# An attention and feed-forward kernel: score units in threes, another order of fills, v one image ahead, relu copies on ScalarE

### What is the reference?

```python
h = concatenate([tok_ref(x), txt], axis=1)            # 32 x 333 x 256
h = h + attn_ref(layernorm(h), W_qkv, b_qkv, W_out, b_out)
h = h + ffn_ref(layernorm(h), fast_b, w_fc, w_proj, u, v, gate)

# attention, 16 heads of 16
scores = einsum('bhqd,bhkd->bhqk', q, k) / sqrt(Hd)
probs = softmax(scores + bias, axis=-1)               # bias: -slope(h) * |query - key|
out = einsum('bhqk,bhkd->bhqd', probs, v)
# feed-forward
h = bitlinear(x, w_fc) + gate * (x @ v.T @ fast_b.T @ u.T)
r = maximum(h, 0.0)
return bitlinear(r * r, w_proj)
```

### What was edited?

The three score units of a step now stand in a row, and the step's general fills follow them. The fills are put into other steps and another order. v01 and v2 are computed for the next image, into v_next, and a DMA copies v_next to v_sb, from which the products pv read; the copy waits for pv3 of the image before. The relu copies of all eight ffn fills are made by ScalarE, where VectorE made four. Images are loaded apart from text, and earlier; their differences, absolute values, sums and clipping stand earlier in the order of GpSimd and ScalarE. In the queue of SyncE the loads of the first group of q_aug and k_aug stand ahead of those of mt2 and h_old. VectorE's layer norms and normalizations stand in one piece per step, where a normalization had been spread over the three units.

```diff
 GENERAL = {
-    0: ([("y2", "late")], [("pv3", "prev")], [("v01", "own")]),
-    1: ([("v2", "own")], [("xt0", "next")], [("xt1", "next")]),
-    2: ([("otok3", "prev")], [("mt1", "own")], [("qk0", "next")]),
-    3: ([("ont1", "prev")], [("qk1", "next")], []),
-    4: ([("proj0", "prev")], [("proj1", "prev")], []),
-    5: ([("pv0", "own")], [("mt2", "own")], [("qk2", "next")]),
-    6: ([("otok0", "own")], [("qk3", "next")], [("x2t0", "prev")]),
-    7: ([("x2t1", "prev")], [], []),
-    8: ([("ffn0", "prev")], [("ffn1", "prev")], [("ffn2", "prev")]),
-    9: ([("pv1", "own")], [("mt3", "own")], [("ffn3", "prev")]),
-    10: ([("otok1", "own")], [("ffn4", "prev")], []),
-    11: ([("ont0", "own")], [("ffn5", "prev")], [("ffn6", "prev")]),
-    12: ([("ffn7", "prev")], [], []),
-    13: ([("pv2", "own")], [("mt0", "next")], []),
-    14: ([("otok2", "own")], [("y0", "prev")], []),
-    15: ([], [("y1", "prev")], []),
+    0: [("xt0", "next"), ("pv3", "prev"), ("y2", "late")],
+    1: [("xt1", "next"), ("otok3", "prev")],
+    2: [("mt1", "own"), ("qk0", "next"), ("ont1", "prev")],
+    3: [("qk1", "next"), ("proj0", "prev")],
+    4: [("proj1", "prev"), ("qk2", "next")],
+    5: [("pv0", "own"), ("mt2", "own")],
+    6: [("x2t0", "prev"), ("qk3", "next")],
+    7: [("x2t1", "prev"), ("v01", "next"), ("otok0", "own")],
+    8: [("ffn0", "prev"), ("ffn1", "prev")],
+    9: [("pv1", "own"), ("ffn2", "prev"), ("mt3", "own")],
+    10: [("otok1", "own"), ("ffn3", "prev"), ("v2", "next")],
+    11: [("ffn4", "prev"), ("ffn5", "prev")],
+    12: [("ffn6", "prev"), ("ffn7", "prev")],
+    13: [("ont0", "own"), ("pv2", "own"), ("mt0", "next")],
+    14: [("otok2", "own"), ("y0", "prev")],
+    15: [("y1", "prev")],
 }
 WEIGHTS = {0: ["low_bv"], 1: ["low01"], 2: ["low23"], 3: ["low45"], 4: ["low67"],
            6: ["w1t0"], 7: ["w1t1"], 8: ["w1t2"], 9: ["w1t3"], 11: ["scale2"],
            14: ["w2t0", "w2t1"], 15: ["w2t2", "w2t3"]}
-SQUARE_AT = {(8, 2): 0, (10, 0): 2, (11, 2): 4, (12, 1): 6}
-ROUND_AT = {(9, 0): 0, (10, 1): 2, (12, 0): 4, (12, 2): 6}
-USES = [use for s in range(STEPS)
-        for use in [u for after in GENERAL[s] for u in after] + [(name, "weights") for name in WEIGHTS.get(s, ())]]
+SQUARE_STEPS = {9: 0, 11: 2, 12: 4, 13: 6}
...
                 nxt = it + 1
                 if has("own", it):
                     load_max("mt1", 1, it)
+                    step_taken(sp, "v2", it, back=1)
+                    if has("prev", it):
+                        take_wait(sp, "pv3", it)
+                    sp.dma_start(v_sb[:, :, :, :], v_next[:, :, :, :]).then_inc(v_loaded, 16)
+                if has("load", it):
+                    wait_alone(sp, tokens_ready, it + 2)
+                    load_images(it + 2)
                 if has("late", it):
                     wait_alone(sp, y_summed, it - 1)
                     sp.dma_start(out[it - 2, 0:2 * P, :].rearrange("(t p) d -> p t d", p=P),
                                  y_sb[:, 0:2, :]).then_inc(stored, 16)
                     sp.dma_start(out[it - 2, 2 * P:S, :], y_sb[0:TXT, 2, :]).then_inc(stored, 16)
+                if has("next", it):
+                    if has("own", it):
+                        scores_done(sp, it, 0)
+                    for part, ready in enumerate((high_ready, middle_ready, low_part_ready)):
+                        wait_alone(sp, ready, 2 * nxt + 1)
+                        load_aug(0, part)
                 if has("own", it):
+                    load_max("mt2", 2, it)
                     wait_alone(sp, h_bias_ready, it + 1)
                     if has("prev", it):
@@ -401,26 +419,14 @@
                     sp.dma_start(h_old[:, :, :], h_bias[:, :, :]).then_inc(h_old_loaded, 16)
                 if has("next", it):
                     if has("own", it):
-                        scores_done(sp, it, 0)
-                    wait_alone(sp, high_ready, 2 * nxt + 1)
-                    load_aug(0, 0)
-                    wait_alone(sp, middle_ready, 2 * nxt + 1)
-                    load_aug(0, 1)
-                if has("own", it):
-                    load_max("mt2", 2, it)
-                if has("next", it):
-                    wait_alone(sp, low_part_ready, 2 * nxt + 1)
-                    load_aug(0, 2)
-                if has("load", it):
-                    wait_alone(sp, xn_ready, it + 2)
-                    wait_alone(sp, h_bias_ready, it + 2)
-                    load_tokens(it + 2)
-                if has("next", it):
-                    if has("own", it):
                         scores_done(sp, it, 1)
                     for part in range(3):
                         load_aug(1, part)
+                if has("load", it):
+                    wait_alone(sp, xn_ready, it + 2)
+                    wait_alone(sp, h_bias_ready, it + 2)
+                    load_text(it + 2)
                 if has("own", it):
                     load_max("mt3", 3, it)
                 if has("next", it):
@@ -436,7 +442,8 @@
                         load_aug(3, part)
...
             def differences(n):
-                wait_alone(pool, tokens_loaded, n * 80 + 80)
+                wait_alone(pool, images_loaded, n * 64 + 64)
                 pool.tensor_tensor(edges[:, 0, :, :], imgA[:, :, 0:IMG], imgB[:, :, 1:IMG + 1], ALU.subtract)
                 pool.tensor_tensor(edges[:, 1, :, :], imgB[:, :, 0:IMG], imgA[:, :, 1:IMG + 1],
                                    ALU.subtract).then_inc(edges_ready, 1)
-            def image_tokens(n):
+            def sum_edges(n):
                 wait_alone(pool, edges_abs, n + 1)
                 pool.tensor_tensor(edges[:, 0, :, :], edges[:, 0, :, :], edges[:, 1, :, :],
                                    ALU.add).then_inc(edges_sum, 1)
+            def image_tokens(n):
                 wait_alone(pool, edges_sum, n + 1)
                 pool.tensor_scalar(h_new[:, 0:2, :], edges[:, 0, :, :], 0.0, 1.0, ALU.max,
                                    ALU.min).then_inc(tokens_ready, 1)
...
                     low_part(nxt, 0)
+                if has("load", it):
+                    differences(it + 2)
+                if has("next", it):
                     if has("own", it):
                         wait_alone(pool, h_old_loaded, it * 16 + 16)
@@ -520,23 +533,19 @@
                                        bias_bc[:, 1:2, :].to_broadcast([P, NT, D]),
                                        ALU.add).then_inc(h_bias_ready, 1)
                     rest(nxt, 1)
+                if has("load", it):
+                    sum_edges(it + 2)
+                    image_tokens(it + 2)
                 if has("next", it):
                     low_part(nxt, 1)
                 if has("prev", it):
-                    low_squares(it, 0)
-                if has("load", it):
-                    differences(it + 2)
-                if has("prev", it):
-                    low_squares(it, 2)
-                if has("load", it):
-                    image_tokens(it + 2)
-                if has("prev", it):
-                    low_squares(it, 4)
-                    low_squares(it, 6)
+                    for m in (0, 2, 4, 6):
+                        low_squares(it, m)
                 if has("load", it):
                     make_rstd(0, it + 2)
...
-                if kind == "ffn" and n % 2 == 0:
+                if kind == "ffn":
...
-                    for i, (what, t, k) in enumerate(UNITS[second]):
+                    for what, t, k in UNITS[second]:
                         if what == "exp" and (got := exp_of(it, p)):
                             exps(*got, t, k, second)
-                        for name, part in GENERAL[s][i]:
-                            if has(part, it):
-                                take_general(name, it)
-                        if (s, i) in SQUARE_AT and has("prev", it):
-                            square(it, SQUARE_AT[s, i])
-                        if (s, i) == (10, 2) and has("load", it):
-                            abs_edges(it + 2)
+                    if s in SQUARE_STEPS and has("prev", it):
+                        square(it, SQUARE_STEPS[s])
+                    for name, part in GENERAL[s]:
+                        if has(part, it):
+                            take_general(name, it)
+                    if s == 8 and has("load", it):
+                        abs_edges(it + 2)
...
             def take_v(name, it, t, n):
+                if has("own", it):
+                    wait_alone(dve, v_loaded, it * 16 + 16)
                 take(name, it, lambda ps: dve.tensor_tensor(
-                    v_sb[:, t:t + n, :, 0:HD],
+                    v_next[:, t:t + n, :, 0:HD],
                     ps[:, 0:n * D].rearrange("p (t h c) -> p t h c", t=n, h=H),
                     bias_bc[:, 0, :].rearrange("p (t h c) -> p t h c", t=1, h=H).to_broadcast([P, n, H, HD]),
                     ALU.add))
...
-                if kind == "ffn" and n % 2:
```

(137 more changed lines are left out.)

### What does the profiler show before the change?

How to read it: one execution, slowest core, us unless ns; L and a number is a source line. 1 busy time by engine, 2 the same in 40 slices (tenths; PEclk the granted TensorE clock), 3 DMA queues, 4 the chain that set the end, 5 groups by cost and what they waited for, 6 DMA issues and landing times.

```text
span 2085.2 us, 51263 instructions
## 1 busy us (share of the span) xinstructions
PE 1823.4 (87%) x15606; PEld 1406.9 (67%) x15606; DVE 1417.6 (68%) x2988; ACT 1014.2 (49%) x2401; POOL 755.4 (36%) x594
## 2 busy tenths in 40 slices
PE   1579989998898999989998999999988989998995
PEld 1347767766676776667776767677676767766775
DVE  3767776677677667767767776776776676677652
ACT  1135545555545555554555554455555545555551
POOL 3123333344333334433334443333444333344312
PEclk9679999999999999999999999999999999999997
DMA  3111111111111111111111111111111111111100
GB/s 89 49 43 55 62 55 49 55 57 57 60 60 48 54 52 59 60 58 61 46 50 57 60 61 56 61 47 50 59 58 63 56 59 48 51 59 56 55 26 13
DMA packets 164467, 113.27 MB, mean 54 GB/s; under 512 B 29162, under 2 KB 159772, under 8 KB 164412
## 3 DMA queue, kind: packets, MB, share of 16 engines
q1 hardware_dynamic: 164432, 112.83, 17.3%
HBM read 22.73 MB, written 10.91 MB: 16 GB/s over the span
## 4 chain that ended last, share of the span: by engine, by line
PE 49%; DVE 16%; issue 12%; SPq 11%; ACT 7%; DMA 3%; DVEq 1%; POOL 1%; ACTq 0%; POOLq 0%
PE bank L1051 22%; PE slot L1001 11%; SPq L378 9%; PE bank L1023 9%; DVE row_max L749 6%; PE slot L1003 4%; DMA k_aug<-qk_parts 3%; ACT probsT L594 3%; ACT xT_high L562 1%; ACT o_normT_high L562 1%; SPq L383 1%; PE bank L1061 1%; DVE h_mid L831 1%; DVE relu_T L840 1%; DVE max_rest L778 1%
## 5 line engine op out<-in xcount | busy, mean ns | idle before, releaser
L594 ACT ACTIVATE probsT<-slot 128x333 f32<-128x333 f32 (+1 forms) x1536 | 600.6, 444 | 502.0 <-PE slot L1003 498.7
L749 DVE TENSOR_REDUCE row_max<-slot 128x2 f32<-128x666 f32 (+1 forms) x768 | 647.2, 844 | 153.5 <-PE slot L1003 140.7
L1001 PE MATMUL slot<-k_aug,q_aug 105*128 105x333 bf16 (+1 forms) x1536 | 359.1, 316 | 58.3 <-DMA k_aug<-qk_parts 43.5
L1003 PEld LDWEIGHTS slot<-diagonal,ident_bf 128*128 128x128 bf16 (+1 forms) x3072 | 325.1, 106 | 125.1
L1003 PE MATMUL slot<-diagonal,ident_bf 128*128 128x128 bf16 (+1 forms) x3072 | 407.2, 213 | 0.0
L1001 PE MATMUL slot<-q_aug,k_aug 108*128 108x333 bf16 (+1 forms) x1536 | 353.5, 312 | 36.0 <-DVE row_max L749 31.8
L494 POOL TENSOR_TENSOR qk<-qk,qk_parts 128x666 f32<-128x666 f32 x64 | 92.7, 1448 | 602.3 <-DVE qk_parts L847 602.3
L471 POOL TENSOR_TENSOR act_T_low<-relu_T,act_T_high 128x666 fp32r<-128x666 f32 x128 | 205.0, 1602 | 257.8 <-DVE act_T_high L880 257.8
L1023 PE MATMUL bank<-probsT,v_sb 128*32 128x333 f32 (+1 forms) x3072 | 245.8, 452 | 2.8 <-DVE w1T_low L656 1.6
L1001 PEld LDWEIGHTS slot<-k_aug,q_aug 105*128 105x128 bf16 (+1 forms) x1536 | 116.6, 106 | 160.0 <-issue 108.9
L1051 PE MATMUL bank<-x2T_high,w1T_high 128*128 128x334 f32 x512 | 185.0, 361 | 42.7 <-DVE relu_T L840 28.9
(11 more groups left out here) (122 smaller groups left out, 3183.6 us busy)
## 6 DMA issues: line engine op xcount, KB each, us to landing
q_aug<-qk_parts SPq DMA_DIRECT2D x768, 41.6 KB, 2.2
k_aug<-qk_parts SPq DMA_DIRECT2D x768, 41.6 KB, 2.2
h_old<-h_bias SPq DMA_DIRECT2D x32, 384.0 KB, 2.7
imgA<-x_dram SPq DMA_DIRECT2D x32, 256.0 KB
out_dram<-x SPq DMA_DIRECT2D x32, 256.0 KB
imgB<-x_dram SPq DMA_DIRECT2D x32, 128.0 KB
imgB<-x_dram SPq DMA_DIRECT2D x32, 112.0 KB
h_new<-txt_dram SPq DMA_DIRECT2D x32, 77.0 KB
```

Source lines behind the costliest of these rows:

```text
L594: last = act.activation(probsT[0:rows(t), h % RING, t, :], slot[k][0:rows(t), i, 0:S], ACT.Exp, scale=slope(h))
L749: dve.tensor_reduce(row_max[0:rows(t), (p // 2) % 2, t, 2 * (p % 2):2 * (p % 2) + 2], slot[k][0:rows(t), :, 0:S], AX.X, ALU.max).then_inc( ...
L1001: pe.matmul(slot[k][0:rows(t), i, 0:S], lhs, rhs, start=True, stop=False)
L1003: last = pe.matmul(slot[k][0:rows(t), i, here], ident_bf[0:rows(t), 0:rows(t)], diagonal[0:rows(t), int(what == "exp"), 0:rows(t)], start= ...
```

### How long did it take before?

| | us |
|---|---|
| time, median of 3 runs | 2087.69 (2086.32 to 2088.88) |
| the profiled execution's own time | 2087.03 |
| its span | 2085.2 |
| TensorE busy (PE, matmuls) | 1823.4 (87%) |
| VectorE busy (DVE) | 1417.6 (68%) |
| ScalarE busy (ACT) | 1014.2 (49%) |
| GpSimd busy (POOL) | 755.4 (36%) |

### Did it help?

The kernel now needs 1.3% more time.

| | before | after |
|---|---|---|
| time, median of 4 runs, us | 2087.01 (2082.45 to 2088.88) | 2114.17 (2110.73 to 2117.02) |
| ratio | | 1.0133, 95% interval 1.011 to 1.0155 |
| span of the profiled execution, us | 2085.2 | 2108.9 |

What follows compares the result with a forecast made beforehand. TensorE was taken to set the pace, with VectorE setting it from 909 to 919 us. New waits of 87 us less 72 us of waits gone gave 2087.7 + 15 = 2103 us, made 2100; range 2045 to 2150 us.

Steps and rivals of the forecast that it cites:

- the slower side: Whole kernel: slower than before, chance 0.52, against 0.39 for faster by over 0.2% and 0.09 for within it.
- TensorE sets the pace, VectorE where it falls behind: Steady state: TensorE is busy 55.99 of 61.6 us an image; from 909 to 919 us VectorE, at 9.03 of 10, sets it.
- x2t0 loses the cover of one fill: x2t0, now ahead of qk3, loses 0.98 us of cover, waiting for a late VectorE with three normalizations of 952 ns in front.
- The late key rows go: TensorE's waits for late key rows, 43.5 us in all, go because the first group's loads move ahead.
- The relu copies on ScalarE save 28.9 us: TensorE's 28.9 us of waits behind VectorE's relu copies go, as ScalarE has room for four more copies an image.
- The copy of v costs nothing: The 768 KB copy lands in twice 2.7 us; the product needing it stands three steps of 3.8 us behind its issue.
- xt0 0.7 us: Step 0: xt0 stands right behind the normalization that follows y1 and waits an estimated 0.7 us.
- third fills of steps 7 and 9 0.5 us each: Steps 7 and 9: the third fill waits for the drain of the first, an estimated 0.5 us each.
- The burst: Fills in a burst behind three units: two banks must be drained while the next fill runs, costing a few waits.

### Why the direction was right and the size was not

The forecast was 2100 us, 12 us more than before; the change took 2114.17 us, 27 us more (ratio 1.0133, interval 1.011 to 1.0155). The range of 2045 to 2150 us held it, and the slower side had the greater chance.

**Main cause.** In each image the transpose x2t0 waits 3.66 us for VectorE's normalization of x, and behind that wait TensorE runs 2.5 us or more at a granted clock of 0.50. (In the kernel before it waited 0.74 us, and not for x but for a bank.) Two things made most of the wait: x2t0 was put ahead of the fill qk3, and GpSimd's differences of the next images were moved beside the normalization, which took 1215 ns a tile in place of 952 ns. With only these two undone (differences behind GpSimd's sum h_bias, x2t0 behind qk3) the changed kernel took 2005.05 us, 109 us less, and was 3.7% faster than the kernel before. The wait is then 1.14 us and the clock stays at 1.00; the period of one image falls from 62.10 to 58.5 us.

The clock has a large share of those 3.6 us. With the differences alone moved back, x2t0 waits 2.12 us in every image; an image took 61.8 us where the clock fell behind that wait, and 59.20 us where it stayed at 1.00. So the fall cost 2.6 us there, while the last 0.98 us of the wait were worth 0.7 us (59.20 to 58.5 us). No run held the clock up behind the full 3.66 us. By estimate from these numbers, the 2.5 us that the wait is shorter are 1.8 to 2.5 of the 3.6 us, and the clock has the other 1.1 to 1.8.

Point by point:

- *TensorE sets the pace, VectorE where it falls behind.* Right. When x2t0 was only put a step later, the time stayed at 2117.96 us, since the waits moved to row maxima (1.92 us) and to a bank that VectorE had still to drain (3.43 us).
- *x2t0 loses the cover of one fill, 0.98 us an image or 29 us in all, and the normalization keeps its 952 ns a tile.* This is the step that failed: the term booked at 0.98 us measured 3.66 us of wait an image, and with the clock behind it the two edits cost 109 us. The exchange alone costs less than was booked: undone in the changed kernel it saved 19 us, made in the kernel before it cost 11 us, and these nearly all in the images in which the clock fell (62.2 us an image against 61.1). Missing was GpSimd: the forecast gave GpSimd's new order no price, while its differences, beside the normalization, slowed VectorE. Undoing that alone saved 38 us (2076.12 us, tiles of 703 ns). Missing was also the clock, at 1.00 in the rows of before: the two edits saved 19 + 38 = 57 us one by one, when the clock still fell in all or in 13 of 20 images, and 109 us together, when it no longer fell.
- *The late key rows go, 43.5 us.* The wait went (2.6 us). In the old order of fills the gain did not follow: with the relu copies moved too, the earlier loads made the kernel before 6 us faster at most, as the wait for row maxima rose from 44.4 to 81.0 us. In the changed kernel that wait is 17.6 us, so there the gain may have come; no run took the earlier loads out of it.
- *The relu copies on ScalarE save 28.9 us.* Right, a little small: alone in the kernel before they saved 37.5 us. In the changed kernel, undoing them made no clear difference (2107.52 us).
- *The copy of v costs nothing.* Right. Without it in the loop the kernel took 2114.15 us. (Two copies in a row cost 16 us.)
- *xt0 0.7 us, third fills of steps 7 and 9 0.5 us each.* About right: xt0 waits 0.5 us. The third fills that wait are those of steps 7, 10 and 13, in one image 0.81, 0.54 and 0.42 us. y0, which waits 0.46 us for GpSimd, was left out.
- *The burst.* The forecast took it for a few bank waits. In the old order of fills the burst alone cost 131 us (2218.44 us); in the new order the waits behind o_norm and o_normT_low, up to 70 us there, are 27 us and less. So the order of fills and the burst belong together, and neither can be priced by itself.

That the time came out near the sum of 2103 us is luck: two errors of opposite sign met. The wait of x2t0 with its clock was booked at 29 us and cost 109, 80 us more. All other terms together were booked at 14 us less than before, 2074 us; without the collision (1.14 us of the wait left) the kernel took 2005 us, 69 us less than that. The relu copies account for 9 of the 69 us; what gave the rest in the new order was not taken apart and stays open.

The Trainium skill, in SBUF — State Buffer, section "Who interferes with whom", says that GpSimd's only pair of ports to this memory is VectorE's second one, and that it is held as an exclusive lock. The trace agrees in its pattern: three tiles of normalization took 3.49 us beside GpSimd instructions of 1.45, 1.13 and 1.13 us, and 406 ns each where GpSimd was idle (xn). By that section of the Trainium skill an instruction such as tensor_scalar takes the pair only in a mode that uses both ports; in which mode VectorE ran the normalization no run here shows.

### What carries over to other kernels?

When a diff reorders an engine that is off the critical path, look which instructions of the limiting engine it will now run beside, and price those at their slow length. Waits of TensorE of 2.7 and 3.7 us in a busy loop were paid twice here, once as the wait and once at half clock behind it, so an edit that shortens such a wait is priced by what the clock does behind it, too: look for images of one run with the same wait and another clock. Before a wait is booked as a gain, look what stands next behind it: in the old order of fills 40 us less of waiting for key rows brought 6 us at most.

### What did the runs show of the hardware?

The granted clock fell to 0.50 in every image behind a wait of 3.66 us (the changed kernel), in 13 of 20 images behind a wait of 2.12 us (differences moved back) and in 6 of 20 behind one of 0.95 us with another of 0.73 us shortly before it (x2t0 ahead of qk3 in the kernel before); behind one of 1.14 us (both undone) it stayed at 1.00. So here the length of one wait did not decide it alone, and what did was not found. At 0.50 six matmuls took 1.81 us in place of 0.92 us, and a fall cost an image 2.6 us in one kernel and 1.1 us in another. The normalization of one tile of 128 x 256 took 406 ns with GpSimd idle, and 703, 952 and 1215 ns on average as more of GpSimd's elementwise work ran beside it.
